# Second attention of a four-layer kernel: its row moves issued by three engines, its value products and folds placed elsewhere

## The chip, the core and the metric

The kernel runs on one core of a Trainium2 chip. The core has five engines with one instruction stream each: PE (TensorE, matmuls and transposes), ACT (ScalarE), DVE (VectorE), POOL (GpSimd) and SP (SyncE, which here only issues DMAs). ACT and POOL can issue DMAs too. Each engine works through its stream in order; engines wait for each other on semaphores. The metric is the device time of one execution in microseconds (us).

## The reference, cut to what matters

The program is four layers on an input of 1024 rows by 256: an attention with 16 heads of 128, a mixture of experts, a second attention with 16 heads of 16, and the same mixture again. The change is in the second attention alone:

```python
def _L0_attn_b_ref(x, w_attn, b_attn, w_proj, b_proj):
    B, T, E = x.shape                      # 1, 1024, 256
    H = N_HEAD                             # 16
    hd = E // H                            # 16
    qkv = x @ w_attn + b_attn
    q, k, v = jnp.split(qkv, 3, axis=-1)
    ...
    q = _apply_rope(q, cos, sin)
    k = _apply_rope(k, cos, sin)
    scores = jnp.einsum('bhtd,bhsd->bhts', q, k)
    causal = jnp.tril(jnp.ones((T, T), dtype=bool))
    scores = jnp.where(causal[None, None], scores, jnp.float32(-jnp.inf))
    attn = jax.nn.softmax(scores, axis=-1) * E ** (-0.5)
    o = jnp.einsum('bhts,bhsd->bhtd', attn, v)
    ...
    return o @ w_proj + b_proj
```

## The kernel before

**Stacks.** The second attention (`attention_b`) first projects queries and keys in eight chunks of 128 x 512 (`project`, PE). ACT adds the bias and writes the high part of each chunk (`qk_hi_out`, L1581), DVE the low part (`qk_lo_out`, L1627). A score must be taken from three pieces (high, low, high) of 16 partitions each, so these pieces are moved by DMA into two tiles, `qst` for queries and `kst` for keys, in which the pieces of one head lie below one another. One move is a `row_move` (L1468): 16 partitions of 512 or 1024 columns. Heads come in pairs, and a pair of pairs is a group; there are four groups of four heads.

**Tasks.** One task is one group and one half of the queries (`TASKS`); tasks 0, 5, 6 and 7 have the first half of the queries and 6 units each, tasks 1 to 4 the second half and 14 units each, 80 in all. Each task is worked twice. In the first pass (`max_scores` on PE, L1723 with the causal mask at L1730) the scores of a unit go to PSUM and DVE takes the row maximum (`max_of`, L1635). When a task's maxima are all there, POOL splits them into two parts (`split_max`, L1541 and L1543), PE turns them (`fold`, L1779, into the PSUM tile `mix_ps`), ACT copies the turned rows (`fold_out`, L1592) and four small DMAs put them into two rows of `qst` below the pieces (`fold_in`, L1512). In the second pass (`scores_t`, L1745) the scores come out turned, with the maximum already taken off by those two rows; ACT takes the exponential (`exp_of`, L1602), POOL cuts what the causal mask forbids (`cut`, L1550), and PE multiplies with the values (`times_v`, L1764). After a task's last block ACT, PE and DVE turn and scale the result (`out_t`, `back` at L1789, `finish`).

**Order.** The order is written out by hand as tables over steps. Step s issues the second pass of unit s, which I call K(s), the product `times_v` that is due in it, T(s), and one or more first passes of units further on, M. `FIRST` is 12: so many first passes stand before step 0. `fold_step[k]` is the step after which task k is folded: 4 for task 1, then 15, 29, 43, 52, 63 and 67. Task 1 begins at step 6, task 2 at 20, task 6 at 68, task 7 at 74. Three PSUM slots go round over K and M in the order in which they are issued, so K(s) needs the slot of the first pass two places back and M the slot of a K.

**The start.** Eight value products (`value`, six matmuls each, two PSUM banks, `pv_ps` and `mix_ps`) give the values; `value_out` on DVE (L1650) takes them out. Two stand before the first maximum, the other six follow the first six maxima one by one. The moves for the first group are `first_group` on SP (query lows, key highs, key lows) and `first_queries` on ACT (query highs, eight moves per half, issued between ACT's evictions of the projections). SP goes on with `pair(2)` to `pair(7)`, twelve moves each, and its queue also holds the `fold_in` DMAs: that of task 0 behind `pair(2)`, that of task 1 behind `pair(5)`, the rest at the end.

Of the kernel before, what the change touches and what calls it, by code (L numbers as in the profile page):

```python
# [1314 lines left out]
def attention_b(nc, scope, m, w, b_values, w_proj, b_proj):  # L1315
# [19 lines left out]
    with ExitStack() as inner:  # L1335
# [101 lines left out]

        masked_until = [sum(masked_key(i) for i in range(s + 1)) for s in range(NU)]
# [13 lines left out]
        early_in = [ak.sem(f"early_in{i}") for i in range(2)]  # L1452
        v_mm, v_out = ak.sem("v_mm"), ak.sem("v_out")
# [17 lines left out]
        with nc.Block() as block:  # L1471
            @block.sync
            def _(sp):
# [5 lines left out]
                sp.dma_start(wp_raw[:, :, :], w_proj).then_inc(wp_in, 16)  # L1479
                sp.dma_start(out_bias[:, :], b_proj.broadcast_to([P, E])).then_inc(wp_in, 16)  # L1480

                def first_group(half, landed):
                    cols = slice(half * C, (half + 1) * C)
                    sp.wait_ge(qk_lo_out, 2 * half + 1)
                    for p in range(2):
                        for r in range(2):
                            row_move(sp, p, r, qst, 1, q_lo[0], cols, landed[p])
# [5 lines left out]
                    sp.wait_ge(qk_lo_out, 2 * half + 2)  # L1493
                    for p in range(2):
                        for r in range(2):
                            row_move(sp, p, r, kst, 2, k_lo[0], cols, landed[p])
# [10 lines left out]
                def fold_in(k):  # L1507
                    g, c = TASKS[k]
                    sp.wait_ge(parts_out, k + 1)
                    for i in range(GH):  # L1510
                        r = i % 2
                        sp.dma_start(f32(qst[64 * r + KM:64 * r + KS, 2 * g + i // 2, c * C:(c + 1) * C]),  # L1512
                                     rows_m[k % 2][2 * i:2 * i + 2, :]).then_inc(folded[k], 16)

                first_group(0, early_in)
                first_group(1, pair_in)
                pair(2)
                fold_in(0)
                pair(3)
                pair(4)  # L1520
                pair(5)
                fold_in(1)
                pair(6)
                pair(7)
                for k in range(2, 8):
                    fold_in(k)

            @block.gpsimd
            def _(pool):
# [23 lines left out]

                split_max(0)
# [12 lines left out]

            @block.scalar
            def _(act):
# [8 lines left out]
                for n in range(8):  # L1578
# [31 lines left out]
                for s in range(STEPS):  # L1610
                    if s < NU:
                        exp_of(s)
                    if s == 4:
# [8 lines left out]
            def _(dve):  # L1622
# [21 lines left out]
                def value_out(t):  # L1644
# [4 lines left out]
                    bank = (pv_ps, mix_ps)[t % 2]  # L1649
# [19 lines left out]
                for i in range(FIRST):  # L1669
                    max_of(i)  # L1670
                    if i + 2 < NT:
                        value_out(i + 2)
# [8 lines left out]
            def _(pe):  # L1681
# [10 lines left out]
                def value(t):  # L1692
                    after(pe, v_out, t - 1)
                    rows = slice(t * P, (t + 1) * P)
                    for e in range(NE):
                        last = three(nc, (pv_ps, mix_ps)[t % 2][:, 0:E], m.xnt_hi[:, e, rows], m.xnt_lo[:, e, rows],
# [13 lines left out]
                def max_scores(i):  # L1710
                    k, t, pairs, c0, c1 = MAXES[i]
                    width = c1 - c0
                    if k < 5 and i == END[k] - len(max_units(TASKS[k][1])):
                        for pair in range(2):
                            pe.wait_ge(early_in[pair] if k == 0 else pair_in[2 * TASKS[k][0] + pair], 16 * 12)
# [55 lines left out]
                def fold(k, outs):  # L1771

                    pe.wait_ge(parts_set, k + 1)
                    if k == 0:
                        pe.wait_ge(v_out, NT)
# [21 lines left out]
                for i in range(FIRST):  # L1797
                    max_scores(i)
                    if i + 2 < NT:
                        value(i + 2)  # L1800
                    if i == END[0] + 1:
                        fold(0, 0)
                folds, outs = 1, 0
# [314 lines left out]
```

## Time and profile before

| | us |
|---|---|
| runs shown: median (lowest to highest) | 1205.55 (1204.65 to 1210.25) |
| profiled execution, its own time | 1212.2 |
| its span | 1210.5 |
| second attention in it, from its first DMA issue to the last `back` | 867.1 to 1058.0 |

Inside the span, PE is busy 1090.9 us (90%), DVE 842.3 (70%), ACT 635.7 (53%), POOL 353.1 (29%). Over the whole span this says little, since the layers have different limits; in the line of 40 slices (30.3 us each) PE shows 9 in nearly all of the first attention, and 4, 8, 6, 8, 8, 8, 8 in the 29th to the 35th slice, in which the second one falls. The same part of the page gives the clock that PE was granted, in tenths of full speed: 9 in the first attention, and 6, 6, 5, 8, 9, 9, 5 in those seven slices. A granted clock of 0.50 means 1.2 GHz, 1.00 means 2.4 GHz.

To read the stage of the second attention one needs the views that cut it out: the order of time (start, duration, engine, line, tile written from tiles read, then in brackets the idle time of the engine before the row and what ended it), the sums of waits by who waited for whom, and the table of stretches with busy time and granted clock.

### The profile page before, as it was taken

To read this page: it belongs to the slowest core of one execution; us is meant where nothing else is said; L and a number is where in the kernel's file an instruction comes from. 1 tells how busy PE (TensorE), PEld (TensorE's weight loads), DVE (VectorE), ACT (ScalarE), POOL (GpSimd) and SP (SyncE) were. 2 spreads that over 40 slices of the span, in tenths; PEclk is the share of its full clock that TensorE was granted. 3 is DMA by queue.
4 is the path that set the end of the run, shared out by engine and by line. 5 is a ranking of instruction groups with operands and counts; after the bars stand their busy time and mean duration, and the time that the engine had idled before them with its cause. 6 is when DMAs were issued, how large, how long until landed. Compare 5 with 4: busy or idle time off the path is not lost. (4 is left out here: it accounts for less than half of the span.)

```text
span 1210.5 us, 22897 instructions
## 1 busy us (share of the span) xinstructions
PE 1090.9 (90%) x7488; PEld 896.6 (74%) x7488; DVE 842.3 (70%) x1878; ACT 635.7 (53%) x1154; POOL 353.1 (29%) x359
## 2 busy tenths in 40 slices
PE   4899999999999999999999968898486888877995
PEld 4799999999999999999999967555353434376453
DVE  5578777877877787787778765675556675155675
ACT  3566656655665665565566633564112667442562
POOL 4333313322432331343233204532101132205232
PEclk9899999999999999999999987999665899568998
DMA  7900000000000000000000029233135200055234
GB/s 213 189 15 14 4 12 14 13 0 13 13 0 13 13 13 0 13 13 0 0 0 1 1 65 305 85 96 112 45 68 88 44 2 2 1 225 146 75 96 131
DMA packets 38740, 65.18 MB, mean 54 GB/s; under 512 B 6358, under 2 KB 29750, under 8 KB 37526
## 3 DMA queue, kind: packets, MB, share of 16 engines
q1 hardware_dynamic: 34326, 53.36, 16.3%
q0 software_dynamic: 3840, 10.51, 2.5%
q8 instruction: 35, 0.57, 0.2%
q10 hardware_dynamic: 512, 0.53, 0.2%
q14 instruction: 27, 0.22, 0.1%
HBM read 39.95 MB, written 17.87 MB: 48 GB/s over the span
## 5 line engine op out<-in xcount | busy, mean ns | idle before, releaser
L448 ACT ACTIVATE a_pt_hi<-a_t_ps 128x512 fp32r<-128x512 f32 x256 | 139.3, 596 | 108.0 <-PE a_t_ps L649 107.6
L525 DVE TENSOR_REDUCE a_neg_max<-a_s_ps 128x1 f32<-128x1024 f32 x128 | 156.1, 1220 | 37.3 <-PE a_s_ps L175 37.0
L533 DVE TENSOR_TENSOR a_pt_lo<-a_t_ps,a_pt_hi 128x512 fp32r<-128x512 f32 x256 | 164.3, 683 | 8.0 <-ACT a_pt_hi L448 1.0
L173 PE MATMUL a_pv_ps<-a_pt_hi,a_v_hi 128*128 128x256 f32 x512 | 154.7, 302 | 1.0 <-DVE a_ot_lo L539 1.0
L502 DVE CUSTOM_DVE_ANT_0 a_junk<-a_qkv 128x128 f32<-128x128 f32 x256 | 99.1, 387 | 78.6 <-ACT a_qkv L412 72.4
L339 POOL TENSOR_TENSOR a_rrms<-a_msq,a_minus_half 128x8 f32<-128x8 f32 x32 | 52.5, 1640 | 333.3 <-DVE a_msq L509 333.3
L436 ACT ACTIVATE a_probs<-a_s_ps,a_neg_max 128x1024 f32<-128x1024 f32 x128 | 143.7, 1122 | 4.1 <-DVE a_neg_max L525 4.1
L175 PE MATMUL a_pv_ps<-a_pt_hi,a_v_lo 128*128 128x256 f32 x512 | 144.3, 282 | 0.0
L174 PE MATMUL a_pv_ps<-a_pt_lo,a_v_hi 128*128 128x256 f32 x512 | 144.1, 282 | 0.0
L412 ACT ACTIVATE a_qkv<-a_mm_ps 128x384 f32<-128x384 f32 x124 | 61.0, 492 | 154.6 <-PE a_mm_ps L175 154.6
L649 PE MATMUL a_t_ps<-m_ident,a_probs 128*128 128x128 f32 x1024 | 132.9, 272 | 0.1
L1635 DVE TENSOR_REDUCE ba_neg<-ba_slot 128x2 f32<-128x1024 f32 (+2 forms) x80 | 87.2, 1114 | 48.5 <-PE ba_slot L1730 34.3
L649 PEld LDWEIGHTS a_t_ps<-m_ident,a_probs 128*128 128x128 f32 x1024 | 117.4, 141 | 4.0 <-issue 1.1
L173 PE MATMUL a_s_ps<-a_qk_hi 128*128 128x512 f32 x256 | 104.0, 406 | 1.6 <-DVE a_qk_lo L517 1.6
L175 PE MATMUL a_s_ps<-a_qk_hi,a_qk_lo 128*128 128x512 f32 x256 | 101.4, 396 | 0.0
L174 PE MATMUL a_s_ps<-a_qk_lo,a_qk_hi 128*128 128x512 f32 x256 | 101.1, 395 | 0.0
L173 PEld LDWEIGHTS a_pv_ps<-a_pt_hi,a_v_hi 128*128 128x128 f32 x512 | 97.2, 190 | 1.2 <-DVE a_pt_lo L533 1.2
L174 PEld LDWEIGHTS a_pv_ps<-a_pt_lo,a_v_hi 128*128 128x128 f32 x512 | 97.3, 190 | 0.0
L175 PEld LDWEIGHTS a_pv_ps<-a_pt_hi,a_v_lo 128*128 128x128 f32 x512 | 97.0, 189 | 0.0
L173 PE MATMUL a_mm_ps<-a_w_hi,m_xnt_hi 128*128 128x384 f32 x248 | 84.2, 339 | 2.3 <-PEq L102 1.7
L175 PE MATMUL a_mm_ps<-a_w_hi,m_xnt_lo 128*128 128x384 f32 x248 | 83.8, 338 | 0.0
L174 PE MATMUL a_mm_ps<-a_w_lo,m_xnt_hi 128*128 128x384 f32 x248 | 83.7, 337 | 0.0
(257 smaller groups left out, 2420.9 us busy)
## 6 DMA issues: line engine op xcount, KB each, us to landing
moe_w_sb<-in_w SPq DMA_DIRECT2D x8, 1408.0 KB, 11.9
sorted_rows_moe<-a_blank SPq DMA_DIRECT2D x8, 771.0 KB
moe_xg<-sorted_rows_moe SPq DMA_DIRECT2D x48, 128.5 KB, 2.1
a_w_raw<-in_w_qkv SPq DMA_DIRECT2D x16, 384.0 KB, 3.1
moe_w_sb<-in_w2a SPq DMA_DIRECT2D x2, 2048.0 KB, 23.0
moe_rows<-results SPq DMA_DIRECT2D x16, 256.0 KB, 4.7
a_wo_raw<-in_w_o SPq DMA_DIRECT2D x1, 2048.0 KB
moe_w_sb<-in_w2b SPq DMA_DIRECT2D x2, 768.0 KB, 16.5
```

What stands on the lines that cost most here:

```text
L173: nc.tensor.matmul(out, w_hi, x_hi, start=start, stop=False, **kw)
L174: nc.tensor.matmul(out, w_hi, x_lo, start=False, stop=False, **kw)
L175: return nc.tensor.matmul(out, w_lo, x_hi, start=False, stop=stop, **kw)
L339: nc.gpsimd.tensor_tensor(rrms[:, tiles, :].rearrange("p t c -> p (t c)"), msq[:, tiles, :].rearrange("p t c -> p (t c)"), minus_half[:, : ...
L412: nc.scalar.activation(qkv[:, i, :], bank_of(p, i)[:, 0:C3], ACT.Copy).then_inc(qkv_out, 1)
L436: nc.scalar.activation(probs[q][:, :], s_ps[q][:, :], ACT.Exp, bias=neg_max[:, q:q + 1], accum_out=sums[c][:, t:t + 1]).then_inc(s_exp, 1)
L448: nc.scalar.activation(pt_hi[J % 2][:, 4 * a:4 * a + 4, (t % 2) * P:(t % 2 + 1) * P], t_ps[a][:, :, :], ACT.Copy).then_inc(p_hi_out, 1)
L502: last = nc.vector.tensor_tensor_reduce(out=junk[:, :], in0=qk, in1=qk, scale=1.0, scalar=0.0, op0=ALU.mult, op1=ALU.add, accum_out=ssq[:, ...
L525: nc.vector.tensor_reduce(neg_max[:, q:q + 1], s_ps[q][:, :], AX.X, ALU.max, negate=True).then_inc(s_max, 1)
L533: nc.vector.tensor_tensor(pt_lo[t // 2 % 2][where], t_ps[a][:, :, :], f32(pt_hi[t // 2 % 2][where]), ALU.subtract).then_inc(p_lo_out, 1)
L649: last = nc.tensor.transpose(t_ps[a][:, k, :], probs[t % 2][:, kb * P:(kb + 1) * P], m.ident[:, :])
L1635: nc.vector.tensor_reduce(neg[:, k, c0 // C, t % HALF, pairs[0]:pairs[-1] + 1, :].rearrange("p i r -> p r i"), slot[slot_of["max", i]][:, ...
```

## The change

1. The row moves of the first group are split over three issuers. SP issues the key highs of both halves and then `pair(2)` to `pair(7)` without a break; ACT issues the query highs of the first half after its fourth eviction instead of after its second, and those of the second half after its eighth instead of after its fourth; POOL issues all the lows (16 moves, `first_lows`, with semaphores of their own).
2. All `fold_in` DMAs go from SP to POOL: 4 for task 0 before step 0, and those of a later task two steps after `fold_step`, between POOL's cuts.
3. The loads of the output projection's weights and bias go from the head of SP's queue to its end; the copy `wp_hi` on ACT goes from step 4 to step 20.
4. A value product now follows every second of the 12 first maxima. The last three use only the bank `pv_ps` (`value_bank`, `LATE` is 5), so that `mix_ps` is free for the fold of task 0.
5. In a step the order on PE is now K, M, T instead of K, T, M.
6. PE's `fold` and ACT's `fold_out` of tasks 1 to 7 come one step later.
7. The first passes no longer wait for all eight projections to be taken out, each waits for those that were in its PSUM slot.

```diff
@@ sync
-                sp.dma_start(wp_raw[:, :, :], w_proj).then_inc(wp_in, 16)
-                sp.dma_start(out_bias[:, :], b_proj.broadcast_to([P, E])).then_inc(wp_in, 16)
...
-                first_group(0, early_in)
-                first_group(1, pair_in)
-                pair(2)
-                fold_in(0)
-                pair(3)
-                pair(4)
-                pair(5)
-                fold_in(1)
-                pair(6)
-                pair(7)
-                for k in range(2, 8):
-                    fold_in(k)
+                first_keys(0, early_in)
+                first_keys(1, pair_in)
+                for p in range(2, HB // 2):
+                    pair(p)
+                sp.dma_start(wp_raw[:, :, :], w_proj).then_inc(wp_in, 16)
+                sp.dma_start(out_bias[:, :], b_proj.broadcast_to([P, E])).then_inc(wp_in, 16)
@@ gpsimd
+                for half in range(2):
+                    first_lows(half, first_lows_in[half])
                 split_max(0)
+                fold_in(0)
                 for s in range(NU):
                     if masked_key(s):
                         cut(s)
+                    if s - 2 in fold_step:
+                        fold_in(fold_step[s - 2])
                     if s in fold_step:
                         split_max(fold_step[s])
@@ scalar
-                    if n == 1:
+                    if n == 3:
                         first_queries(0, early_in)
-                    if n == 3:
-                        first_queries(1, pair_in)
+                first_queries(1, pair_in)
...
-                    if s in fold_step:
-                        fold_out(fold_step[s])
+                    if s - 1 in fold_step:
+                        fold_out(fold_step[s - 1])
@@ tensor
-                        pe.wait_ge(qk_lo_out, 8)
+                        pe.wait_ge(qk_lo_out, 4 + 2 * turn.index(unit))
...
                 for i in range(FIRST):
                     max_scores(i)
-                    if i + 2 < NT:
-                        value(i + 2)
                     if i == END[0] + 1:
                         fold(0, 0)
+                    if i % 2:
+                        value(2 + i // 2)
...
                         scores_t(s)
+                        for i in beside(s):
+                            max_scores(i)
                     if s in pv_step:
                         times_v(*pv_step[s])
-                    if s < NU:
-                        for i in beside(s):
-                            max_scores(i)
-                    if s in fold_step:
-                        fold(fold_step[s], outs)
+                    if s - 1 in fold_step:
+                        fold(fold_step[s - 1], outs)
```

How the order comes out, at three places. In these rows a line number, the operation, the tile written from the tiles read, the shape and a count stand in the order of the engine's stream. POOL at the start of the second attention, before: after its memsets come the split of task 0's maxima and the first cuts.

```order
L1530 MEMSET ba_two_ones 2x1024
L1531 MEMSET ba_v_ext 128x8x16
L1532 MEMSET ba_v_ext 128x8x15
L1541 CAST ba_parts<-ba_neg 128x16
L1543 TENSOR_TENSOR ba_parts<-ba_neg,ba_parts 128x16
L1550 AFFINE_SELECT ba_pt<-ba_pt 128x2x128 x4
```

The same place in the changed kernel, from the lows of the second half on to the cuts of task 0.

```order
L1476 DMA ba_qst<-m_xnt 16x512 x4
L1476 DMA ba_kst<-m_xnt 16x512 x4
L1524 CAST ba_parts<-ba_neg 128x16
L1526 TENSOR_TENSOR ba_parts<-ba_neg,ba_parts 128x16
L1553 DMA ba_qst<-ba_rows_m 2x512 x4
L1533 AFFINE_SELECT ba_pt<-ba_pt 128x2x128 x4
L1533 AFFINE_SELECT ba_highs<-ba_highs 128x4x128
```

POOL's stream now holds the moves of the lows (eight per half) ahead of the split, and four DMAs of a fold among its cuts. PE at the fold of task 0, before: the tail of the last value product, two maxima of task 1, the fold, four more maxima, and K(0).

```order
L174 MATMUL ba_mix_ps<-wb_lo,m_xnt_hi 128x256
L175 MATMUL ba_mix_ps<-wb_hi,m_xnt_lo 128x256
L1723 MATMUL ba_slot<-ba_kst,ba_qst 128x512 x4
L1779 MATMUL ba_mix_ps<-m_ident,ba_parts 8x128 x4
L1723 MATMUL ba_slot<-ba_kst,ba_qst 128x512 x8
L1745 MATMUL ba_slot<-ba_qst,ba_kst 128x512 x2
```

And in the changed kernel.

```order
L174 MATMUL ba_pv_ps<-wb_lo,m_xnt_hi 128x256
L175 MATMUL ba_pv_ps<-wb_hi,m_xnt_lo 128x256
L1733 MATMUL ba_slot<-ba_kst,ba_qst 128x512 x4
L1789 MATMUL ba_mix_ps<-m_ident,ba_parts 8x128 x4
L173 MATMUL ba_pv_ps<-wb_hi,m_xnt_hi 128x256
```

The fold of task 0 stands behind the third of the six late value products, where before it stood behind all six; the other three products now stand between the fold and K(0). PE around the fold of task 1, before: K(4), two maxima, the fold, K(5), T(5), three maxima, K(6), which is task 1's first.

```order
L1745 MATMUL ba_slot<-ba_qst,ba_kst 128x256 x4
L1723 MATMUL ba_slot<-ba_kst,ba_qst 128x512 x4
L1779 MATMUL ba_mix_ps<-m_ident,ba_parts 8x128 x4
L1745 MATMUL ba_slot<-ba_qst,ba_kst 128x128 x4
L1764 MATMUL ba_pv_ps<-ba_pt,ba_v_ext 32x384 x4
L1723 MATMUL ba_slot<-ba_kst,ba_qst 128x512 x6
L1745 MATMUL ba_slot<-ba_qst,ba_kst 128x512 x2
```

And in the changed kernel.

```order
L1755 MATMUL ba_slot<-ba_qst,ba_kst 128x256 x4
L1733 MATMUL ba_slot<-ba_kst,ba_qst 128x512 x4
L1755 MATMUL ba_slot<-ba_qst,ba_kst 128x128 x4
L1733 MATMUL ba_slot<-ba_kst,ba_qst 128x512 x6
L1774 MATMUL ba_pv_ps<-ba_pt,ba_v_ext 32x384 x4
L1789 MATMUL ba_mix_ps<-m_ident,ba_parts 8x128 x4
L1755 MATMUL ba_slot<-ba_qst,ba_kst 128x512 x2
```

The fold of task 1 is now the last thing ahead of K(6), and in a step the maxima stand ahead of the product with the values.

## Rows read from the trace of the kernel before

**Rows 1.** Stretches: busy us (count) of PE, PEld, DVE, ACT, POOL; clock, DMA, GB/s.
```profile
882.00:887.00 5.00, 0.54 (x5) 0.34 (x3) 2.73 (x5) 2.42 (x4) 0.00 (x0) 0.98 0.33 77
888.00:909.00 21.00, 19.50 (x94) 12.84 (x91) 14.34 (x17) 1.87 (x2) 0.42 (x2) 0.50 0.30 57
909.00:934.00 25.00, 16.70 (x100) 8.24 (x100) 16.88 (x17) 6.28 (x8) 3.28 (x8) 0.57 0.54 95
952.00:1033.00 81.00, 70.86 (x680) 31.27 (x680) 52.31 (x57) 53.01 (x63) 22.09 (x42) 1.00 0.01 2
1034.00:1058.00 24.00, 22.84 (x128) 9.08 (x128) 1.36 (x4) 12.31 (x16) 5.83 (x13) 0.50 0.00 1
```
**Rows 2.** Order of time, the start of the stage: start, us, engine, line, [idle before].
```profile
875.26 0.39 PE L175 MATMUL ba_slot<-m_xnt_hi,wb_lo 128*128 128x512 f32 x1
...
878.51 5.00 ACTq L1468 DMA_DIRECT2D ba_qst<-ba_highs  x8
...
883.55 2.42 ACT L1581 ACTIVATE ba_highs<-ba_slot,wb_bias 128x512 fp32r<-128x512 f32 x4 [4.49 <-issue]
...
884.27 2.73 DVE L1627 SCALAR_TENSOR_TENSOR ba_lows<-ba_slot,wb_bias,ba_highs 128x512 f32<-128x512 f32 x4 [4.35 <-ACT ba_highs L1581]
...
886.92 0.41 DVE L1650 TENSOR_TENSOR ba_v_ext<-ba_pv_ps,ba_v_bias 128x256 f32<-128x256 f32 x1
...
887.15 0.48 PE L1723 MATMUL ba_slot<-ba_kst,ba_qst 48*128 48x128 f32 x2 [4.61 <-DVE ba_lows L1627]
```
**Rows 3.** Order of time, from the third value product to K(0).
```profile
888.25 0.58 PE L173 MATMUL ba_pv_ps<-wb_hi,m_xnt_hi 128*128 128x256 f32 x1
...
903.81 1.01 PE L1779 MATMUL ba_mix_ps<-m_ident,ba_parts 128*8 128x128 f32 x4
...
904.75 1.95 PE L1723 MATMUL ba_slot<-ba_kst,ba_qst 48*128 48x512 f32 x6
...
905.47 2.46 SPq L1512 DMA_DIRECT2D ba_qst<-ba_rows_m  x4
...
909.14 0.80 PE L1745 MATMUL ba_slot<-ba_qst,ba_kst 50*128 50x512 f32 x2 [1.32 <-issue]
```
**Rows 4.** Order of time, the fold of task 1 and K(6).
```profile
923.56 0.60 PE L1779 MATMUL ba_mix_ps<-m_ident,ba_parts 128*8 128x128 f32 x4
...
925.98 1.65 PE L1723 MATMUL ba_slot<-ba_kst,ba_qst 48*128 48x512 f32 x6
...
930.98 2.43 SPq L1512 DMA_DIRECT2D ba_qst<-ba_rows_m  x4
...
934.62 0.79 PE L1745 MATMUL ba_slot<-ba_qst,ba_kst 50*128 50x512 f32 x2 [6.99 <-issue]
```
**Rows 5.** Order of time, POOL's own DMAs in the mixture before, 128 rows each.
```profile
742.36 0.96 POOL L896 DMA_INDIRECT sorted_rows_moe<-moe_rows,moe_slot_i  x1 [0.30 <-issue]
743.63 0.96 POOL L896 DMA_INDIRECT sorted_rows_moe<-moe_rows,moe_slot_i  x1 [0.30 <-issue]
```
**Rows 6.** DMA issues of the whole span: queue, count, KB, us to landing.
```profile
sorted_rows_moe<-moe_rows,moe_slot_i POOLq DMA_INDIRECT x32, 2.5
ba_qst<-ba_highs ACTq DMA_DIRECT2D x16, 32.0 KB, 2.0
```
**Rows 7.** Waits in 865:1056: who waited for whom, us in total, times, longest.
```profile
PE ba_slot L1745 <- DVE ba_neg L1635: 6.1, 11, 0.8
PE ba_mix_ps L1779 <- POOL ba_parts L1543: 4.4, 5, 1.9
```
**Rows 8.** Order of time, POOL's cuts and PE around K(20), and the last fold.
```profile
957.26 0.41 POOL L1550 TENSOR_SCALAR_AFFINE_SELECT ba_pt<-ba_pt 128x256 f32<-128x256 f32 x1 [0.28 <-ACT ba_pt L1602]
958.77 0.64 POOL L1550 TENSOR_SCALAR_AFFINE_SELECT ba_highs<-ba_highs 128x512 f32<-128x512 f32 x1 [1.11 <-ACT ba_highs L1602]
...
960.54 0.64 PE L1764 MATMUL ba_pv_ps<-ba_highs,ba_v_ext 128*32 128x256 f32 x8
...
1034.09 1.02 PE L1779 MATMUL ba_mix_ps<-m_ident,ba_parts 128*8 128x128 f32 x4 [1.89 <-POOL ba_parts L1543]
```
**Rows 9.** The page's costliest groups: DVE's row maxima of this stage.
```profile
L1635 DVE TENSOR_REDUCE ba_neg<-ba_slot 128x2 f32<-128x1024 f32 (+2 forms) x80 | 87.2, 1114 | 48.5 <-PE ba_slot L1730 34.3
```

More of the change, by code:

```diff
@@ L1436, in masked_key, with value_bank @@
             return kb >= TASKS[k][1] * HALF
+        assert FIRST == 2 * NT - 4
+        LATE = 2 + (END[0] + 1) // 2
+        def value_bank(t):
+            return pv_ps if t >= LATE or t % 2 == 0 else mix_ps
         masked_until = [sum(masked_key(i) for i in range(s + 1)) for s in range(NU)]
@@ L1452, in attention_b @@
         early_in = [ak.sem(f"early_in{i}") for i in range(2)]
+        first_lows_in = [[ak.sem(f"lows_in{half}{i}") for i in range(2)] for half in range(2)]
         v_mm, v_out = ak.sem("v_mm"), ak.sem("v_out")
@@ L1478, in _, with first_keys @@
                                  two_ones[:, :].unsqueeze(1).broadcast_to([2, HB // 2, N])).then_inc(ones_in, 16)
-                sp.dma_start(wp_raw[:, :, :], w_proj).then_inc(wp_in, 16)
-                sp.dma_start(out_bias[:, :], b_proj.broadcast_to([P, E])).then_inc(wp_in, 16)
-                def first_group(half, landed):
+                def first_keys(half, landed):
                     cols = slice(half * C, (half + 1) * C)
[L1484 to L1487, printed above, removed]
                     sp.wait_ge(qk_hi_out, 2 * half + 2)
@@ L1492, in first_group @@
                                 row_move(sp, p, r, kst, k, f32(k_hi[0]), cols, landed[p])
[L1493 to L1496, printed above, removed]
                 def pair(p):
@@ L1552, in cut, with first_lows, fold_in @@
                         .then_inc(st_cut, 1)
+                def first_lows(half, landed):
+                    cols = slice(half * C, (half + 1) * C)
+                    pool.wait_ge(qk_lo_out, 2 * half + 1)
+                    for p in range(2):
+                        for r in range(2):
+                            row_move(pool, p, r, qst, 1, q_lo[0], cols, landed[p])
+                    pool.wait_ge(qk_lo_out, 2 * half + 2)
+                    for p in range(2):
+                        for r in range(2):
+                            row_move(pool, p, r, kst, 2, k_lo[0], cols, landed[p])
+                def fold_in(k):
+                    g, c = TASKS[k]
+                    pool.wait_ge(parts_out, k + 1)
+                    for i in range(GH):
+                        r = i % 2
+                        pool.dma_start(f32(qst[64 * r + KM:64 * r + KS, 2 * g + i // 2, c * C:(c + 1) * C]),
+                                       rows_m[k % 2][2 * i:2 * i + 2, :]).then_inc(folded[k], 16)
+                for half in range(2):
+                    first_lows(half, first_lows_in[half])
                 split_max(0)
+                fold_in(0)
                 for s in range(NU):
@@ L1670, in _ @@
                     max_of(i)
-                    if i + 2 < NT:
-                        value_out(i + 2)
+                    if i % 2:
+                        value_out(2 + i // 2)
                 for s in range(STEPS):
@@ L1692, in value @@
                 def value(t):
-                    after(pe, v_out, t - 1)
+                    after(pe, v_out, t - 1 if t < LATE else t)
                     rows = slice(t * P, (t + 1) * P)
                     for e in range(NE):
-                        last = three(nc, (pv_ps, mix_ps)[t % 2][:, 0:E], m.xnt_hi[:, e, rows], m.xnt_lo[:, e, rows],
+                        last = three(nc, value_bank(t)[:, 0:E], m.xnt_hi[:, e, rows], m.xnt_lo[:, e, rows],
                                      w.hi[:, e, 2 * E:3 * E], w.lo[:, e, 2 * E:3 * E], e == 0, e == NE - 1)
@@ L1714, in max_scores @@
                         for pair in range(2):
-                            pe.wait_ge(early_in[pair] if k == 0 else pair_in[2 * TASKS[k][0] + pair], 16 * 12)
+                            if k < 2:
+                                pe.wait_ge((early_in, pair_in)[k][pair], 16 * 8)
+                                pe.wait_ge(first_lows_in[k][pair], 16 * 4)
+                            else:
+                                pe.wait_ge(pair_in[2 * TASKS[k][0] + pair], 16 * 12)
                     slot_free(("max", i))
@@ L1774, in fold @@
                     if k == 0:
-                        pe.wait_ge(v_out, NT)
+                        pe.wait_ge(v_out, LATE)
                     after(pe, parts_out, k)
```

13 lines of the change are left out of this document (3 added, 10 removed).

## The prediction

> **What bounds the kernel now.** I read the table of stretches first, then the order of time at the places where PE stands still, then the sums of waits, all in the second attention. It has four parts. In the start, PE is idle nearly all of 882 to 887 and then busy 19.50 of 21 us, but at a granted clock of 0.50 [rows 1]: first a wait, then PE's own work. From 909 to 934 PE is busy 16.70 of 25 us [rows 1], and the gap is one wait: 6.99 us ahead of K(6) [rows 4]. From 952 to 1033 PE is busy 70.86 of 81 us at full clock, from 1034 on 22.84 of 24 at 0.50 [rows 1]; there PE sets the pace and waits are short. So time that goes in the first two parts is kept, as what follows is PE's own work, and time in the third is a matter of waits below 1 us.
>
> **Part A: up to K(0).** ACT issues eight moves from 878.51 (5.00 us, 0.63 each), and only then takes out the last four projections (883.55, 2.42 us); DVE's lows follow and end at 887.00; the first maximum waited for them [rows 2]. PE had ended the fourth projection at 875.65 [rows 2]. With ACT's moves behind its fourth eviction: 875.7 + 0.7 + 5.0 + 2.4 = 883.8 for the eighth eviction, about 1.0 more for the last low as now, and 0.4 for the first value's eviction on DVE [rows 2]: 885.2. That is when the third value product can start; the first two maxima fit before it, since the query moves land by 881.4 - 0.6 + 2.0 = 882.8 [rows 2, 6], and POOL's first eight moves, begun after the first low at 871.6, land by 882 at 1 us each.
>
> Now that product starts at 888.25, and from there PE is busy without a pause to the end of the fold, 904.82 [rows 3]: 16.6 us. The same work is left, less one maximum (1.1, as from 887.15 to 888.25 [rows 2, 3]), plus the four maxima of task 1 that come before K(0) (1.95 for three, so 2.6 [rows 3]): 18.1 us at half clock, and K(0) at 903.3 in place of 909.14. As the clock is still at 0.98 in 882 to 887 [rows 1], the first product may run at twice the speed, 0.7 less; I count half of that. A is -6.2 (-4.5 to -7.5). The fold of task 0 is not late: three value products and four maxima, some 7 us, stand between it and K(0), and its four DMAs on POOL need less. What hides them is the half clock; at full clock they would show by 1 to 2 us.
>
> **The price X of a DMA on POOL.** No plain DMA of POOL is in the trace. The nearest rows are POOL's DMAs with 128 rows, started 1.27 us after one another and landing after 2.5, and ACT's plain moves, 0.63 each and landing after 2.0 [rows 2, 5, 6]. These new ones have 16 rows, or 2 in a fold, on POOL's queue; I take the middle, X = 0.95, and keep 0.63 to 1.27.
>
> **Part B: K(0) to K(6).** Now 25.5 us. PE is through with step 5 at 925.98 + 1.65 = 927.63; the fold had ended at 924.16, its rows left only at 930.98, behind SP's moves of `pair(5)`, and K(6) began at 934.62 [rows 4]. After: PE's work up to the end of step 5 with its fold is the same 18.5 us after K(0), the fold now last. Then ACT's copy, 0.65 from fold to first issue as in task 0 [rows 3], and three issues and a landing on POOL, 3X + 2.5 = 5.4. In all 24.5, B is -1.0 (-1.9 to 0). SP's queue no longer delays this fold, but nothing of PE's covers the new chain: a wait of 6 us takes the place of one of 7. The gain is in the start, not here.
>
> **Part C: the middle and the tail.** Gains: five folds waited for POOL's parts on PE, 4.4 us [rows 7]; a step later the parts are there. K waited eleven times for a maximum, 6.1 us [rows 7]. With M ahead of T, K has T's time more, but M, which needs the slot of the K before, loses it and waits for the exponential. A maximum takes 1.1 us on DVE [rows 9], an exponential about 1.0 on ACT (53.01 us for 63 instructions, the wide ones longer than the mean of 0.84 [rows 1]), so the waits change place and shrink by about 0.2 each: -2.0 (0 to -6).
>
> Losses: for tasks 2, 3 and 4 the four DMAs stand on POOL between the cuts. In task 1, the cut that ended at 957.67 would be followed by 4X = 3.8 us of DMAs, then by the cut that now starts at 958.77 (0.64): 962.1. T(20), which needs it, started at 960.54 [rows 8]. So 1.6 us, three times: +4.7 (+1 at X = 0.63, +8.6 at 1.27). For task 6 the DMAs leave after a cut near K(65) and land after K(68) is due; I take the last fold's wait of 1.89 us [rows 8] as exchanged for that: +1.9. C is -4.4 - 2.0 + 4.7 + 1.9 = +0.2 (-6 to +6). The two loads moved to SP's end and `wp_hi` at step 20 cost nothing: SP's 72 moves for pairs 2 to 7, 0.63 each from about 884, end near 930, and K(20) starts near 960 now.
>
> **The sum.** -6.2 - 1.0 + 0.2 = -7.0 us. In the profiled execution (span 1210.5, 1212.2 with what lies around it) that gives 1205.2; that execution was 6.7 us above the median of the runs shown, 1205.55, against which I forecast: **1198.5 us**.
>
> A rule speaks against three issuers: the Trainium skill, "DMA: Bandwidth & Descriptors", section "Issuing engines are not separate DMA queues", says that transfers from all issuers run on the same DMA engines, so that a second issuer saves only the issue time, usually small beside the transfer. Here the rows differ: issuing eight moves takes 5.0 us, the landing 2.0, and the engines are 0.33 busy [rows 1, 2, 6]. By the rule the first maximum would come no earlier, the fourth rival.
>
> **The rivals.** First, **POOL's DMAs are dear** (X = 1.27). For it: they are POOL's [rows 5]; against: they had 128 rows. B loses 1.0, the three cuts 3.9, the lows of the first half land near 884.2, 1 us after the queries, +0.9. Gain 1.2: 1204.4.
>
> Second, **the clock stays at 2.4 GHz** in the start, as PE's idle 5 us before 887 shrink to about 1. Then DVE bounds it: 14 maxima of steps 0 to 5 take 15.6 us [rows 9] where PE took 18.5; the start gains another 1.5. 4.4 more: 1194. Against it: PE was nearly saturated at 0.50 for 21 us [rows 1] and was not given more. The Trainium skill ("TensorE: Matmul & The Clock Gate", part 1) says that activity releases the throttle; these rows don't bear that out for this work.
>
> Third, **slower: POOL's DMAs ahead of the cuts drop the clock in the middle.** The clock, 1.00 until 1033, was 0.50 after PE's wait of 1.89 us [rows 1, 8]. The wait at T(20) is 4X - 2.2; from X = 1.03 on it is as long. At half clock, work that is 0.87 dense [rows 1] loses 4 us in 10, and 5 for each of three dips makes 15. With X = 1.27: 1204.4 + 15, less 5 in waits that vanish at half clock, 1214. Against it: waits of about 0.8 in the same stretch [rows 7] did not drop it.
>
> Fourth, **the transfers share the engines**, and the three issuers' moves land no earlier than now. Then two maxima (2.2) and the 18.1 us follow on 887.15, K(0) comes at 907.4, and of A's 6.2 us 1.7 stay: 1203.
>
> **How the numbers follow.** Forecast 0.48, dear DMAs 0.20, full clock 0.17, clock dips 0.10, shared engines 0.05. A measurement here tells about 0.5%, 6 us, from no change; faster by that is below 1199.5. The forecast case is there in about seven of ten, full clock always: 0.51. Slower by 6 us is the third rival: 0.10. The rest, 0.39, is within. The range, 1190.5 to 1207: above it lies the third rival, below it cheap DMAs (X = 0.63, -4 in C) together with full clock.
>
> **What the changed profile would show.** First maximum at 883 to 884, third value product near 885, K(0) near 903, K(6) near 927.5; POOL's DMA rows 0.63 to 1.27 apart; PE without waits at the folds; at T(20) a wait of about 1.6 for a cut. I am wrong in A if PE waits for POOL's lows, in B if K(6) comes over 7 us after the fold, in C if the clock leaves 1.00 between the start of task 2 and the last fold, or if M's wait for the exponential is longer than K's was for the maximum.

## The result and the profile after

The changed kernel takes 1190.2 us (median of four executions, 1187.8 to 1193.7). Measured beside it, the kernel before took 1207.9: a ratio of 0.9851, 95% interval 0.9802 to 0.9901. A second measurement gave 0.9862 (0.9822 to 0.9902). I had forecast 1198.5, from a gain of 7.0; the gain is 17.6 in the means, and 1190.2 lies just below the range.

Its stretches (length, then busy us and count of PE, PEld, DVE, ACT, POOL, then granted clock, DMA share, GB/s) run from the first maximum to K(0), to K(6), to the fold of task 2, to the last fold, to the last `back`; [rows 1] answer to them:

```profile
881.71:898.02 16.31, 15.34 (x100) 11.09 (x100) 14.36 (x19) 1.87 (x2) 2.47 (x6) 0.69 0.58 102
898.02:921.90 23.88, 15.84 (x101) 7.21 (x101) 16.95 (x18) 5.88 (x7) 5.28 (x12) 0.69 0.58 101
921.90:940.83 18.93, 17.80 (x133) 7.59 (x134) 11.85 (x13) 10.74 (x12) 1.18 (x4) 0.76 0.36 71
940.83:1016.91 76.08, 68.79 (x676) 30.93 (x675) 50.78 (x54) 52.03 (x63) 31.02 (x60) 1.00 0.01 3
1016.91:1031.51 14.60, 11.83 (x115) 5.02 (x115) 1.36 (x4) 11.36 (x16) 7.61 (x16) 1.00 0.01 2
```

The same five stretches of the kernel before, cut at the rows that I had used:

```profile
887.15:909.14 21.99, 20.34 (x100) 13.71 (x101) 14.99 (x19) 1.87 (x2) 0.42 (x2) 0.50 0.29 56
909.14:934.62 25.48, 16.70 (x100) 8.24 (x101) 16.74 (x17) 6.28 (x8) 3.28 (x8) 0.57 0.53 94
934.62:954.58 19.96, 18.05 (x128) 7.56 (x128) 11.03 (x13) 10.73 (x11) 1.18 (x4) 0.75 0.46 81
954.58:1034.09 79.51, 68.94 (x669) 30.74 (x669) 50.88 (x55) 51.91 (x61) 21.32 (x40) 1.00 0.01 2
1034.09:1056.93 22.84, 21.77 (x124) 8.37 (x125) 1.36 (x4) 12.31 (x16) 5.80 (x12) 0.50 0.01 1
```

PE's counts agree over the whole (1125 and 1121 before), so the work is the same. The borders at the folds have moved: a fold now stands a step later, so some matmuls of the old last stretch lie ahead of it. POOL's counts are higher in the change because its DMAs stand among its instructions. Two stretches stand out, and both have another clock: the first (21.99 to 16.31 us, 0.50 to 0.69) and the last (22.84 to 14.60, 0.50 to 1.00). In order of time, the start (against [rows 2, 3]):

```profile
870.30 2.09 POOL L1476 DMA_DIRECT2D ba_qst<-m_xnt  x4 [3.44 <-DVE m_xnt L1633]
...
873.17 5.22 ACTq L1476 DMA_DIRECT2D ba_qst<-ba_highs  x8
...
881.71 0.33 PE L1733 MATMUL ba_slot<-ba_kst,ba_qst 48*128 48x128 f32 x2 [1.71 <-DVE ba_lows L1633]
...
891.97 1.01 PE L1789 MATMUL ba_mix_ps<-m_ident,ba_parts 128*8 128x128 f32 x4
...
898.02 0.50 PE L1755 MATMUL ba_slot<-ba_qst,ba_kst 50*128 50x512 f32 x2
```

and the fold of task 1 with K(6), then K(20) of task 2 (against [rows 4, 8]):

```profile
916.17 1.02 PE L1789 MATMUL ba_mix_ps<-m_ident,ba_parts 128*8 128x128 f32 x4
917.22 0.59 ACT L1598 ACTIVATE ba_rows_m<-ba_mix_ps 8x512 f32<-8x512 f32 x1 [4.08 <-PE ba_mix_ps L1789]
918.10 2.01 POOL L1553 DMA_DIRECT2D ba_qst<-ba_rows_m  x4 [4.25 <-ACT ba_rows_m L1598]
...
921.90 0.80 PE L1755 MATMUL ba_slot<-ba_qst,ba_kst 50*128 50x512 f32 x2 [4.72 <-issue]
...
946.33 0.50 PE L1755 MATMUL ba_slot<-ba_qst,ba_kst 50*128 50x512 f32 x2 [0.43 <-issue]
```

Four DMAs of a fold take POOL 2.01 us, so X is 0.50, below the lower end of what I had kept (0.63 to 1.27). The landings (queue, count, KB, us from issue to landing), against [rows 6]:

```profile
ba_qst<-ba_highs ACTq DMA_DIRECT2D x16, 32.0 KB, 2.8
ba_qst<-ba_rows_m POOLq DMA_DIRECT2D x32, 4.0 KB, 1.6
```

In this table the times count from the stage's first DMA issue; the second line of a kernel is another execution:

| us | first maximum | K(0) | K(6) | last fold | last `back` |
|---|---|---|---|---|---|
| before | 20.05 | 42.04 | 67.52 | 166.99 | 189.83 |
| before again (e9) | 20.07 | 42.06 | 68.15 | 170.45 | 185.67 |
| change | 16.16 | 32.47 | 56.35 | 151.36 | 165.96 |
| change again (e5) | 17.07 | 30.92 | 54.82 | 153.42 | 168.03 |
| e10 | 17.07 | 31.52 | 55.43 | 148.52 | 162.77 |
| e8 | 15.66 | 30.23 | 50.64 | 144.84 | 159.08 |

The whole execution in three parts (ahead of the second attention, the second attention, behind it), for the kernel before, its second execution, the change and its second execution:

```profile
0.00:867.10 867.10, 804.29 (x5504) 727.71 (x5504) 648.78 (x1505) 482.76 (x920) 277.46 (x238) 0.97 0.15 43
867.10:1058.04 190.94, 162.31 (x1184) 81.87 (x1184) 100.79 (x114) 88.16 (x106) 33.30 (x69) 0.78 0.20 38
1058.04:1210.50 152.46, 124.27 (x801) 86.98 (x800) 92.71 (x259) 64.75 (x128) 42.35 (x52) 0.85 0.41 134
```
```profile
869.23:1055.56 186.33, 155.63 (x1184) 79.51 (x1184) 100.78 (x114) 88.17 (x106) 33.18 (x69) 0.82 0.20 39
1055.56:1206.20 150.64, 121.52 (x800) 84.47 (x800) 92.20 (x259) 64.12 (x128) 42.19 (x52) 0.89 0.42 135
```
```profile
865.55:1032.17 166.62, 144.68 (x1184) 74.09 (x1184) 100.86 (x114) 87.06 (x106) 56.67 (x117) 0.89 0.23 44
1032.17:1186.10 153.93, 123.08 (x800) 87.06 (x800) 92.78 (x259) 64.74 (x128) 42.45 (x52) 0.86 0.41 132
```
```profile
868.98:1037.66 168.68, 145.41 (x1184) 73.57 (x1184) 100.38 (x114) 87.38 (x106) 56.85 (x117) 0.88 0.23 43
1037.66:1190.60 152.94, 123.02 (x801) 87.04 (x800) 92.70 (x259) 64.74 (x128) 42.50 (x52) 0.86 0.41 133
```

So the gain lies in the second attention: 21.0 us in the mean of two executions each, with its clock up from 0.78 and 0.82 to 0.89 and 0.88. Behind it the change takes 1.9 us more. The two executions of the kernel before lie 2.8 us above that kernel's mean, so 21.0 is somewhat too much.

### The profile page after: what moved, and what is told of

Read it like the earlier page. It is cut to its first block and busy times, and to the rows that moved or that the text cites. A ratio compares the mean times of both kernels' runs of the same rounds, so it can differ in the third digit from the quotient of the medians.

```text
span 1186.1 us, 22899 instructions
## 1 busy us (share of the span) xinstructions
PE 1072.2 (90%) x7488; PEld 889.0 (75%) x7488; DVE 840.3 (71%) x1878; ACT 634.5 (53%) x1154; POOL 376.4 (32%) x407
```

## The experiments

Executions of one kernel differ, and their time goes with their mean granted clock: within each of eleven kernels a clock higher by 0.01 goes with 6.9 us less (151 executions, standard error 0.25, remaining scatter 1.6). So I split each gain into what is left at the same clock and what goes with a changed mean clock. The mean clock covers the whole span, so this is a regression, not a measurement of the stage. It also books as "clock" what the change itself does to the clock. Intervals are two standard errors. The ratio compares a run with the kernel before beside it, the means compare with all 68 executions; against those beside it alone, the last column shifts by up to 0.9 us. The clocks of e8 and e10 (0.942 to 0.949) lie at or above the highest of before (0.942), so there the split reaches beyond the data of before.

| kernel | executions | median us | ratio (95%) | mean clock | mean against before | of it at the same clock |
|---|---|---|---|---|---|---|
| before | 68 | 1207.0 | | 0.9329 | | |
| change | 10 | 1189.4 | 0.9862 (0.9822 to 0.9902) | 0.9424 | -17.6 | -11.0 ± 1.2 |
| e1 last fold later | 10 | 1201.6 | 0.9970 (0.9939 to 1.0001) | 0.9365 | -4.2 | -1.7 ± 1.1 |
| e2 folds and order | 5 | 1197.6 | 0.9920 (0.9883 to 0.9957) | 0.9360 | -11.6 | -9.4 ± 1.5 |
| e3 moves | 10 | 1199.2 | 0.9948 (0.9911 to 0.9984) | 0.9385 | -6.5 | -2.7 ± 1.1 |
| e4 values | 10 | 1202.2 | 0.9980 (0.9949 to 1.0011) | 0.9364 | -3.4 | -1.0 ± 1.1 |
| e11 moves and values | 12 | 1200.7 | 0.9946 (0.9918 to 0.9973) | 0.9358 | -6.6 | -4.6 ± 1.0 |
| e7 T first | 8 | 1192.6 | 0.9886 (0.9846 to 0.9927) | 0.9416 | -14.3 | -8.3 ± 1.2 |
| e6 price doubled | 6 | 1218.3 | 1.0108 (1.0070 to 1.0145) | 0.9247 | +10.2 | +4.6 ± 1.4 |
| e10 folds on SP | 6 | 1183.8 | 0.9806 (0.9765 to 0.9846) | 0.9457 | -22.9 | -14.1 ± 1.5 |
| e8 and early fold | 6 | 1182.1 | 0.9808 (0.9772 to 0.9844) | 0.9472 | -25.9 | -16.0 ± 1.5 |

### e1, e4, e9: is the tail's clock made by the last fold's wait?

e1 moves one fold of the kernel before, on PE (shown) and in the same way ACT's copy of it:

```diff
+        fold_at = {s + (k == 7): k for s, k in fold_step.items()}
-                    if s in fold_step:
-                        fold(fold_step[s], outs)
+                    if s in fold_at:
+                        fold(fold_at[s], outs)
```

> The kernel before with one thing altered: the fold of task 7 stands one step later on TensorE and ScalarE (after K(68), its maxima and T(68)); nothing else moves. Theory 'clock': the gain behind K(62) in the changed kernel, 9.8 us relative to the stage's start, is the granted clock, which TensorE's wait of 1.89 us at this fold pulled to 0.50; without the wait the clock stays at 1.00 from 1034 to 1058 and this one edit gives 8 to 10 us. Rival 'waits': only the wait itself goes, 1.9 us at most, the clock falls all the same, and the rest of the 9.8 us comes from the new order of K, M and T.

Measured: 1.7 us at the same clock, about what the rival had; 4.2 in the means, the rest with a clock that is higher by 0.0036, at the edge of noise. The wait did not go, it fell from 1.89 to 1.04:

```profile
1035.86 0.60 PE L1780 MATMUL ba_mix_ps<-m_ident,ba_parts 128*8 128x128 f32 x4 [1.04 <-POOL ba_parts L1544]
```

In its profile the tail ran at 1.00; but so it can with the wait. e9 is the kernel before, unedited:

> The kernel before once more, for a second profile of the same program. Theory 'the wait sets the clock': TensorE waits 1.89 us at the last fold again, and from there to the end the clock is 0.50 again, some 22.8 us. Theory 'chance': the wait is there again, but nothing follows from it for certain; at 1.00 the tail takes 15.2 us, as in the fourth experiment, where the same code had the same wait.

Its last fold in order of time, and the stretch from there to the last `back`:

```profile
1039.68 0.60 PE L1779 MATMUL ba_mix_ps<-m_ident,ba_parts 128*8 128x128 f32 x4 [1.89 <-POOL ba_parts L1543]
```
```profile
1039.68:1054.90 15.22, 12.75 (x124) 5.33 (x125) 1.37 (x4) 11.96 (x16) 5.69 (x12) 1.00 0.01 2
```

The same wait of 1.89 as in [rows 8], and behind it 15.22 us at 1.00 in place of 22.84 at 0.50. So the 0.50 of the whole tail belongs to one execution, and of the 8.2 us in the profile comparison 7.6 cannot be booked to the change as they stand. Theory "clock" falls in its strict form: a wait of 1.89 can be followed by the drop, and need not be. That the wait has nothing to do with it is not shown either. e3, e4 and e11 have the same fold with the same wait of 1.89, and e4's tail ran at 1.00; the tails of e3 and e11 dropped for a part:

```profile
1033.71:1050.84 17.13, 15.62 (x124) 6.26 (x124) 1.36 (x4) 11.79 (x16) 5.74 (x12) 0.80 0.01 2
```
```profile
1027.68:1044.80 17.12, 15.58 (x124) 6.25 (x124) 1.36 (x4) 11.81 (x16) 5.77 (x12) 0.80 0.01 2
```

With the wait of 1.89 three tails of five lost clock. Of the seven profiles in which this fold waited 1.04 us or less (e1, e2, e7, e8, e10 and the change twice) none did; e6, whose tail lost clock too, has longer waits elsewhere and is left out. So the change may well make the drop rarer; twelve executions do not settle it.

### e3, e4, e11: the start

e3 takes the three issuers alone; e4 the value products alone, its core on PE being

```diff
                 for i in range(FIRST):
                     max_scores(i)
-                    if i + 2 < NT:
-                        value(i + 2)
                     if i == END[0] + 1:
                         fold(0, 0)
+                    if i % 2:
+                        value(2 + i // 2)
```

> The kernel before with the three issuers of the first row moves only (queries behind the fourth eviction on ScalarE, lows on GpSimd, keys and all later pairs on the sync engine, the two loads behind them); value products, folds and order of steps stay. Theory 'issue': the first maximum comes 3.9 us earlier, and TensorE's work to K(0) is the same at a clock of 0.50, so K(0) and the whole gain 3 to 5 us. Theory 'start at full clock': the shorter idle ahead of the first maximum keeps 1.00, K(0) comes 8 to 10 us earlier and the gain is as much. Rival 'shared engines' of the prediction: the moves land no earlier, 0 to 1.7 us.

> The kernel before with the value products spread only (one behind every second first maximum, the banks as in the change, the fold of task 0 between them); row moves, folds of the other tasks and order of steps stay. Theory 'same work': everything still lies ahead of K(0) on a TensorE that is busy 19.5 of 21 us at half clock; K(0) stays within 1 us, the whole within 1 us, the fold of task 0 is several us earlier and unused. Rival 'VectorE': the maxima that came in a row behind the last value product had TensorE wait for VectorE; spread, K(0) comes 3 to 5 us earlier.

> The kernel before with the third and fourth experiments' edits together, the whole change of the start: three issuers and value products spread; folds and order of steps as before, their DMAs on the sync engine. At equal clock the moves alone gave 2.7 us and the values alone 1.1. Theory 'sum': 3.8 together (the prediction had 6.2), K(0) between 30.9 and 32.5 us behind the stage's start as in the two profiles of the changed kernel. Theory 'VectorE': with the moves alone TensorE's faster clock was of no use, because the last six first maxima came in a row and VectorE bounds those; together 5 us or more. In both the clock between the first maximum and K(0) is well over 0.50.

Measured at the same clock: 2.7, 1.0 and, for both, 4.6 ± 1.0. That agrees with a sum (3.7 of the parts) and does not rule out the 5 of the rival theory. K(0) came at 32.95 in e11, near the 32.47 of the change. The first maximum in e3 came 4.5 us earlier (15.53), so the rival of shared engines falls; K(0) came 4.5 us earlier too (37.58), and in e4 2.7 us earlier (39.30), at 0.63 in place of 0.50, so part of that is clock. The stretch up to K(0) in e3 and e11:

```profile
883.90:905.95 22.05, 18.94 (x101) 12.94 (x101) 15.82 (x21) 1.87 (x2) 0.41 (x2) 0.59 0.28 53
```
```profile
884.58:902.08 17.50, 16.76 (x100) 11.96 (x101) 15.12 (x20) 1.87 (x2) 0.42 (x2) 0.61 0.41 77
```

At nearly the same clock the spread saves 4.5 us of this stretch once the moves are early: without it, PE idles 3.1 us there. In this the theory "VectorE" is borne out, though not in the total.

The new start also has more clock in this stretch. The code of before ran it at 0.50 three times (before, e9 and e1) and at 0.77 once (e2); e3 and e4, with half of the change, at 0.59 and 0.63. With the whole new start it was 0.61 (e11), 0.69, 0.69 (e7), 0.88 (e8), 0.93 (e6), 0.94 (e10) and 1.00. The last is the second execution of the change, and there DVE is busy all the time:

```profile
886.05:899.90 13.85, 11.27 (x100) 8.18 (x100) 13.85 (x19) 1.87 (x2) 2.47 (x6) 1.00 0.62 111
```

So part of what the table books as clock is probably an effect of the new start.

### e2, e7: the later folds and the order of K, M and T

> The kernel before with M ahead of T in every step and every fold one step later on TensorE and ScalarE; the row moves and the folds' DMAs stay on the sync engine. By my prediction's terms for the middle and tail without its losses for POOL's DMAs: 4.4 + 2.0 + at most 1.9 = 6 to 8 us, none of it ahead of K(6). Theory 'clock': the same, and the tail at a clock of 1.00 on top: 12 to 13 us. Rival 'POOL': the middle gains only because the folds' DMAs left the sync engine; then under 3 us.

e7 undoes the order in the changed kernel:

```diff
                         scores_t(s)
-                        for i in beside(s):
-                            max_scores(i)
                     if s in pv_step:
                         times_v(*pv_step[s])
+                    if s < NU:
+                        for i in beside(s):
+                            max_scores(i)
```

> The changed kernel with T ahead of M in every step, as before the change; folds one step later, issuers and value products stay. By my prediction's terms the order is worth 2.0 us (0 to 6) and the later folds 4.4: so 2 us slower than the changed kernel. Rival 'order': the order is most of what the second experiment gave at equal clock (9.6 us), because K then no longer waits for VectorE; 5 us or more slower, with some 6 us of waits of K for a maximum back.

Measured: e2 gives 9.4 ± 1.5 at the same clock, above my terms' 6 to 8, though the interval touches 8. The rival "POOL" falls, since e2's DMAs stayed on SP. In its profile the start, with the code of before, ran at 0.77 and K(0) came at 39.39: chance as well. e7 is 2.7 ± 1.5 us slower than the change, so the order is worth about that, and the rival with 5 or more falls. By difference the later folds give most of the rest; no run has them alone. PE's waits in e2 from K(6) on (who waited for whom, us, times, longest), then the one that e7 brings back:

```profile
PE ba_slot L1723 <- ACT ba_pt L1602: 2.4, 5, 0.7
PE ba_slot L1723 <- ACT ba_highs L1602: 2.0, 3, 0.7
PE ba_slot L1723 <- ACT m_xnt L1602: 1.4, 3, 0.5
PE ba_mix_ps L1779 <- POOL ba_parts L1543: 0.8, 2, 0.5
```
```profile
PE ba_slot L1755 <- DVE ba_neg L1641: 6.7, 14, 0.9
```

Of [rows 7], K's 6.1 us for maxima are gone and the folds' 4.4 are 0.8; M's new waits for the exponential are 5.8. The waits changed place, as I had said, but hardly shrank; the sum of waits alone does not give 9.4. PE's idle time between K(6) and the last fold does more: 12.5 us before (99.47 less 86.99 busy), 6.7 in e2, 8.4 in the change.

### e6, e10, e8: the price of POOL's DMAs

e6 splits each fold's DMA in two, so that a fold costs POOL 4.0 us:

```diff
+                        for part in range(2):
+                            cols = slice(part * C // 2, (part + 1) * C // 2)
...
+                                           rows_m[k % 2][2 * i:2 * i + 2, cols]).then_inc(folded[k], 16)
```

> The changed kernel with each DMA of a fold split into two of half the columns, so that a fold has eight on GpSimd's queue: 8 times 0.5 = 4.0 us, about the 3.8 that my prediction booked for four. Theory 'price': that price was the error in the middle; then K(6) comes 2.0 us later against the stage's start, T(20) and its two likes wait for their cuts 1.5 to 2 us each, the last fold's task 1 to 2, and the whole is 7 to 10 us slower than the changed kernel at the same clock. Rival 'cover': TensorE has other work where the cuts come late, and the whole is at most 3 us slower, K(6)'s 2.0 among them.

Measured: 27.8 us slower than the change in the means, 15.6 of them at the same clock. POOL's queue, then PE, then two stretches of e6:

```profile
946.67 4.00 POOL L1556 DMA_DIRECT2D ba_qst<-ba_rows_m  x8
950.67 0.65 POOL L1533 TENSOR_SCALAR_AFFINE_SELECT ba_highs<-ba_highs 128x512 f32<-128x512 f32 x1
951.26 0.64 POOL L1533 TENSOR_SCALAR_AFFINE_SELECT m_xnt<-m_xnt 128x512 f32<-128x512 f32 x1
```
```profile
951.83 0.79 PE L1758 MATMUL ba_slot<-ba_qst,ba_kst 50*128 50x512 f32 x2 [2.42 <-issue]
```
```profile
948.00:952.00 4.00, 1.46 (x12) 0.55 (x14) 1.74 (x2) 0.56 (x2) 3.90 (x8) 0.94 0.03 4
952.00:956.00 4.00, 4.00 (x26) 1.51 (x28) 1.97 (x2) 2.70 (x4) 0.00 (x0) 0.50 0.00 0
```

K(20) waits 2.42 us (the cuts end at 951.90, so T(20) would have waited no less), K(34) 2.43, K(48) 2.24, and behind each of the three the clock is 0.50. That is my third rival, at a price of 4.0 us for a fold, close to the 3.8 that the forecast itself had. K(6) waited 6.85 us in place of 4.72, the 2 us expected; with the three waits, in place of 0.43, 0.44 and 0.3, that makes 8 us, the size that "price" had foreseen. The 15.6 are more than that even at the same clock. "Price" had no clock in it, and the regression takes off only an average price of clock; what the other 7 or 8 us are is not shown.

e10 puts the folds of tasks 2 to 7 on SP's queue; e8 also puts the fold of task 1 behind K(5) and two of its DMAs on ACT's queue:

The first cut is in both, the second in e8 alone:

```diff
+                for k in range(2, 8):
+                    fold_in(sp, k, range(GH))
...
                         scores_t(s)
+                        if s - 1 == fold_step_of_1:
+                            fold(1, outs)
```

> The changed kernel with one of the two edits of the eighth experiment: the folds of tasks 2 to 7 on the sync engine's queue, the fold of task 1 as in the change. If the waits of 0.4 to 0.6 us at K(20), T(20) and their likes are all that GpSimd's DMAs cost, it is 1 to 2 us faster than the changed kernel at the same clock, and the other 3 to 4 of the 4.9 us belong to the fold of task 1. Rival: the short waits also cost clock in the middle (0.91 there in the second profile of the changed kernel); then the middle stays at 1.00 and the mean clock rises by 0.002 to 0.004 too, 2 to 3 us more.

> The changed kernel with two edits for its waits: the fold of task 1 stands right behind K(5), ahead of M and T of that step, and two of its four DMAs go out on ScalarE's queue; the folds of tasks 2 to 7 go out on the sync engine's queue, idle by then, so that no DMA stands ahead of a cut. Expected: K(6)'s wait of 4.72 us falls to about 1 (fold 3.2 us earlier, its last DMA 1.0 earlier, and the step's M and T in that time), 3 to 4 us; the waits of 0.4 to 0.6 at K(20), T(20) and their likes go, 1 to 3 us; in all 4 to 6 us faster than the changed kernel at the same clock. Rival: TensorE only waits later, for VectorE's maxima; under 2 us.

Measured: e10 is 5.3 us faster than the change (1189.7 to 1184.4 in the means), 3.1 ± 1.6 at the same clock and 2.2 with a clock higher by 0.0033 ± 0.0032. That is what the rival had, but its clock part barely clears the noise. Its DMAs on SP, its middle and its tail (74.32 and 14.25 us, against 76.08 and 14.60 in the change, also at 1.00):

```profile
943.72 2.47 SPq L1484 DMA_DIRECT2D ba_qst<-ba_rows_m  x4
```
```profile
942.47:1016.79 74.32, 68.54 (x677) 30.82 (x675) 50.78 (x54) 52.38 (x63) 21.20 (x40) 1.00 0.01 3
1016.79:1031.04 14.25, 11.76 (x115) 4.98 (x115) 1.36 (x4) 10.99 (x16) 5.70 (x12) 1.00 0.01 2
```

e8 takes another 3.0 us, 5.0 at the same clock against the change, as expected. K(6)'s wait fell from 4.72 to 1.23:

```profile
917.30 0.80 PE L1765 MATMUL ba_slot<-ba_qst,ba_kst 50*128 50x512 f32 x2 [1.23 <-DMA ba_qst<-ba_rows_m]
```

e8 is the best kernel here: 1182.1 us, ratio 0.9808 (0.9772 to 0.9844) to before, and in the means 0.7% below the change.

### e5: the change again

> The changed kernel once more, for its spread and a second profile. Executions of the kernel before lie between 1200.7 and 1214.1 us, and their time falls by 7.2 us for each 0.01 that the mean granted clock is higher (26 executions, 0.924 to 0.942). Theory 'clock by chance': the changed kernel has such a line too, some 11 us below that of before at the same clock; the tail's clock of 1.00 and the 0.69 of the start in its first profile are not the same in every execution. Theory 'clock by the change': all executions lie near 0.943, and both profiles show 1.00 from the last fold on and about 0.69 up to K(0).

Both theories are half right. Ten executions of the change have clocks from 0.935 to 0.947, against 0.921 to 0.942 before: the chance is there, and the mean is higher. In this profile the start ran at 1.00, and the middle dropped. K(34) in order of time and a stretch behind it:

```profile
969.99 0.50 PE L1755 MATMUL ba_slot<-ba_qst,ba_kst 50*128 50x512 f32 x2 [0.47 <-issue]
```
```profile
972.00:982.00 10.00, 10.00 (x72) 4.91 (x76) 5.12 (x8) 5.31 (x6) 3.80 (x1) 0.56 0.01 2
```

In the first profile K(34) waited 0.44, and the clock stayed at 1.00.

## Why the prediction was wrong, step by step

Two steps failed: the start was summed at half clock, and the gain of later folds and new order was booked too small against losses on POOL booked too large. For the clock of all that follows the sum had no term. By stage, in the two profiles of each kernel:

- Up to K(6) the change is 11.2 to 13.3 us earlier where A and B had 7.2; 9.6 to 11.1 of that are there at K(0), where A had 6.2.
- From K(6) to the last `back`, with the tail of before taken at 1.00 (e9), 114.7 us became 109.6: 5.1 us less, where C had +0.2. Executions that drop there (0.50 in the tail of the first, 0.94 in the middle of the change's second) take 7.6 and 3.5 us more.

Below the range I had put cheap DMAs together with full clock in the start, and given that pair no chance. Both came: X was 0.50, and the start ran at 0.69 and 1.00.

The regression divides the gain otherwise. At the same clock the parts add up: start -4.6 (e11), folds and order -9.4 (e2), together -14.0, and e10, which has both and hardly any POOL DMAs behind task 1, shows -14.1. POOL's DMAs cost 3.1 of that, which leaves the -11.0 of the change. Mine were -6.2, -1.0 and +0.2.

- **Part A, the first maximum: right.** 3.9 us earlier against the stage's start, within 883 to 884 when taken so; 3.0 in the second execution. POOL's lows were in time: what PE waited for is DVE's `ba_lows`. ACT's queries landed after 2.8 us in place of the 2.0 of [rows 6], but issuing eight of them took 5.22, and the fourth rival fell. The Trainium skill, "DMA: Bandwidth & Descriptors", section "Issuing engines are not separate DMA queues", has the transfers of all issuers run on the same DMA engines. The longer landing agrees with that; no run isolates it.
- **Part A, up to K(0): the step "18.1 us at half clock" failed.** The stretch took 16.31 us at 0.69 and 13.85 at 1.00 in the second profile. My second rival was there, at a chance of 0.17, and in the second profile in its own form: DVE, busy 13.85 of 13.85 us, set the pace. At the same clock the start gives 4.6, less than my 6.2; with its clock, K(0) came 9.6 to 11.1 us earlier.
- **The price X: wrong.** 0.50, not 0.95; [rows 5] was the wrong neighbour: those DMAs are indirect and have 128 rows (which of the two makes them dear is not shown; from 2 to 16 rows the price did not rise). The landing was 1.6 us, not 2.5.
- **Part B: the mechanism right, the size near.** K(0) to K(6) is 23.88 and 23.90 against 25.48 and 26.09, -1.6 to -2.2 for my -1.0; the wait of 4.72 took the place of 6.99, for the chain from fold to landing, as said.
- **Part C, gains: undersized.** I had 6.4 and left the last fold's wait as exchanged; 9.4 ± 1.5 is what e2 gave.
- **Part C, losses: the place, the kind and the size of the wait were wrong.** I had 6.6 us, 4.7 of them at T(20) and its likes. The waits are at K(20), K(34) and K(48), for the rows' landing, and come to 1.2 us in all. e10, without these DMAs, is 2.1 us shorter in middle and tail at 1.00, and 3.1 at the same clock by the regression; 5.3 in the means, near my 6.6, hold 2.2 of clock, for which I had no term. My own sign of being wrong here, a clock that leaves 1.00 in the middle, came in the second execution alone.
- **The point from which the third rival decides was set too fine.** I put it at X = 1.03 and the forecast at 0.95. e6, at 4.0 us for a fold (in eight DMAs, not four), was 10.2 us slower than before: at about my own price the third rival would have come. That it did not is luck: X was lower than I took it, and that made up for a point set too high.
- **The clock as a property of a place: the step that cost most.** I read 0.50 in the start and in the tail as fixed and formed the terms from one execution, whose mean clock was 0.924, while this kernel has 0.921 to 0.942. The change gains 6.6 of its 17.6 us with a mean clock that is 0.0095 ± 0.0028 higher; I had no term for that. This and 4.0 us in the terms (3.0 in folds and order, 2.5 in POOL's DMAs with part B, less 1.6 in the start, rounded) are the missing 10.6.

Whether fewer and shorter waits of PE raise the mean clock is argued, not shown apart: the kernels order themselves so (e6 0.9247 with waits over 2.2 us, the change 0.9424 with 0.4, e10 0.9457 without those in the middle, e8 0.9472 with K(6)'s at 1.23 too), but the last two steps are within the noise or barely out of it, and no run changed the waits and nothing else. What decides after which wait the clock drops stays open.

## What to carry to other kernels

A granted clock in one profile is one draw: compare the same stretch in two executions before a term of a sum rests on it, and set the difference of two kernels against their mean clocks. A short DMA on an engine that also computes costs what stands behind it in that queue; where another queue is idle, its place is there, even if each issue costs a little more. Where a forecast lies just short of the point from which its worst rival decides, and that point comes from one execution, the rival deserves more than a small chance.

## What the runs showed of the hardware

- A DMA of 2 rows on POOL's queue takes POOL 0.50 us, one of 16 rows 0.48 to 0.52; on ACT's queue 0.65 (5.22 us for eight), on SP's 0.62 for the folds (2.47 for four). I had expected POOL to be the dearest. From the issue to the landing: 1.6 us for 2 rows on POOL in the change, 2.1 for those that e10 leaves there.
- The same program, with the same wait of 1.89 us ahead of the same fold, ran all that follows in the stage at 0.50 in one execution and at 1.00 in another; of five profiles with this wait three lost clock in the tail, of seven with 1.04 us or less (e6 left out) none. After a wait of 0.47 us at K(34) the clock dropped once, after 0.44 it did not; after 2.42, 2.43 and 2.24 it was 0.50 each time.
- Half clock is not twice the time: the tail took 22.84 us against 15.22, and over all executions one us at half clock goes with 0.29 us more (6.9 us for 0.01 of a span of 1200, which is 24 us at 0.50).
